# A four-layer graph network: first layer finished span by span, and batch norm and layer norm behind it in 13 chunks

**Trace summary.** One profiled execution on the slowest core, in us unless ns is written; L12 is line 12 of the kernel. 1 busy time (PEld: TensorE's weight loads), 2 busy tenths in 40 slices (PEclk: granted clock), 3 DMA queues, 4 the chain that ended last, 5 costly groups with the idle time before them and its releaser, 6 DMA issues.

```text
span 8880.7 us, 172234 instructions
## 1 busy us (share of the span) xinstructions
PE 6754.8 (76%) x30696; PEld 5315.9 (60%) x30696; DVE 3824.2 (43%) x15951; ACT 1707.8 (19%) x5850; POOL 6169.3 (69%) x6458
## 2 busy tenths in 40 slices
PE   5577777777768777777776666666666999999999
PEld 3466666666645555555554444444444888888887
DVE  4555555555653333333333333333333444444444
ACT  0233333333300000000000011100001222222222
POOL 2377777777604777777776777777776777777776
PEclk9999999999985555555555555555555555555555
DMA  2122222222202222222222222222222222222222
GB/s 66 49 63 63 63 63 63 62 64 63 62 15 73 64 63 63 63 63 63 63 63 61 70 69 70 70 70 70 69 69 66 80 79 80 79 79 80 79 79 72
DMA packets 544316, 592.05 MB, mean 67 GB/s; under 512 B 241889, under 2 KB 427353, under 8 KB 543674
## 3 DMA queue, kind: packets, MB, share of 16 engines
q0 software_dynamic: 206336, 422.99, 17.5%
q1 hardware_dynamic: 240378, 117.17, 5.2%
q10 hardware_dynamic: 96960, 46.41, 2.0%
HBM read 524.53 MB, written 61.32 MB: 66 GB/s over the span
## 4 chain that ended last, share of the span: by engine, by line
PE 46%; POOL 24%; issue 14%; DVE 8%; DMA 5%; DVEq 1%; SPq 1%; ACT 1%; POOLq 0%; ACTq 0%
PE bank L1226 45%; POOL ring L897 24%; DMA ring<-h_table,idx 5%; DVE U L527 1%; DVE U L525 1%; SPq L910 1%; DVE S L451 0%; PE bank L1229 0%; DVEq L262 0%; DVE U L502 0%; DVE U L522 0%; DMA u_table<-CD 0%; PE bank L1377 0%; DVE run_b L565 0%; DVE S L515 0%
## 5 line engine op out<-in xcount | busy, mean ns | idle before, releaser
L897 POOL DMA_INDIRECT ring<-h_table,idx x4836 | 4618.0, 955 | 1998.8 <-issue 1489.2
L1226 PE MATMUL bank<-S,ring 128*128 128x32 f32 x12920 | 3592.7, 407 | 544.0 <-DMA ring<-h_table,idx 449.9
L1226 PEld LDWEIGHTS bank<-S,ring 128*128 128x128 f32 x12920 | 3059.7, 320 | 1047.9 <-issue 813.5
L897 POOL DMA_INDIRECT ring<-a_table,idx x1612 | 1536.4, 953 | 515.1 <-issue 513.6
L1146 ACT ACTIVATE U<-U,eps_c 64x1 f32<-64x1 f32 x606 | 178.4, 294 | 3582.6 <-DVE U L720 3570.4
L1226 PE MATMUL bank<-S,CD 64*128 64x128 f32 x3224 | 834.2, 437 | 19.4 <-DMA S<-b_table 10.1
L1226 PE MATMUL bank<-S,ones 128*1 128x32 f32 x3224 | 426.4, 224 | 500.1 <-DMA ring<-h_table,idx 411.4
L1226 PEld LDWEIGHTS bank<-S,CD 64*128 64x128 f32 x3224 | 716.9, 325 | 100.0 <-issue 87.0
L451 DVE TENSOR_TENSOR S<-iota,dloc 128x128 f32<-128x128 f32 (+1 forms) x1615 | 469.3, 291 | 544.2 <-PE bank L1226 283.2
L1117 ACT ACTIVATE U<-U 128x139 f32<-128x139 f32 x1624 | 496.1, 307 | 442.2 <-DVE U L502 442.0
L1226 PEld LDWEIGHTS bank<-S,ones 128*1 128x1 f32 x3224 | 149.4, 81 | 620.6 <-issue 542.2
(11 more groups left out here) (205 smaller groups left out, 6858.0 us busy)
## 6 DMA issues: line engine op xcount, KB each, us to landing
ring<-h_table,idx POOLq DMA_INDIRECT x4836
CD<-in_ea_rows SPq DMA_DIRECT2D x403, 64.0 KB
ring<-a_table,idx POOLq DMA_INDIRECT x1612
U<-u_table SPq DMA_DIRECT2D x1218, 8.7 KB
xh_table<-U ACTq DMA_DIRECT2D x202, 64.0 KB
U<-xh_table SPq DMA_DIRECT2D x202, 64.0 KB
U<-in_ea_cols SPq DMA_DIRECT2D x58, 154.0 KB
ea_rows<-in_ea_cols SPq DMA_DIRECT2D x58, 154.0 KB
```

The lines of the kernel that those rows point to most:

```text
L897: g.indirect_dma_start(out=ring[:, c, j, :], out_offset=None, in_=tables[l][:, :], in_offset=bass.IndirectOffsetOnAxis(ap=idx[:, p, k:k + ...
L1226: return nc.tensor.matmul(to, l_, r_, start=start, stop=stop)
```

**Old kernel.**

- median of 3 runs: 8864.56 us (8864.18 to 8864.88)
- profiled execution, its time: 8882.5 us
- profiled execution, its span: 8880.7 us
- PE busy: 6754.8 us (76%)
- PEld (weight load) busy: 5315.9 us (60%)
- POOL busy: 6169.3 us (69%)
- DVE busy: 3824.2 us (43%)
- ACT busy: 1707.8 us (19%)
- mean granted TensorE clock: 0.647

**Computes.**

```python
h = relu(layernorm(x))                       # layer 0: attention
alpha = (q[dst] * (k[src] + e)).sum(-1) * scale
ex = exp(alpha - segment_max(alpha, dst)[dst])
w = ex / segment_sum(ex, dst)[dst]
out = segment_sum((v[src] + e) * w[:, None], dst) + h @ Wskip.T + bskip
r = relu(out)
x = x + gamma * (r - r.mean(0)) * rsqrt(r.var(0) + eps) + beta   # batch norm
h = relu(layernorm(x))                       # layer 1: mean of neighbours
x = x + h @ W_self + b_self + (segment_sum(h[src], dst) / deg) @ W_neigh
# layer 2: weighted sums of h[src]; layer 3: an MLP on (h[src], h[dst], edge_attr)
```

**Modification.** In layer 0 each superstep n now also completes a span of 224 nodes whose sums were closed by superstep n-1: VectorE copies 224 columns of A and C aside (`stage0`), TensorE multiplies them by Wv and spreads the denominators over 128 partitions (`span`), VectorE divides, adds the skip term and applies relu (`divide0`, `finish0`). The result stays transposed, feature by partition, so batch norm is a statistic along the free axis. The softmax of a superstep is issued on VectorE ahead of the last addition. The skip term is now one product of 250 columns in a node step, with its bias added on the way out. Behind layer 0, batch norm, residual and layer norm go in 13 chunks of up to 512 nodes over ScalarE, TensorE and VectorE, and each chunk's h is stored as it is ready. The self term is computed in 13 chunks after that, while the gathers of layer 1 may begin. The edge weights of layer 2 are loaded per superstep of 28 tiles and no longer at once.

```diff
@@ VectorE, preparation
-  v.tensor_scalar(R[0:NPT, bass.ds(n * 2 * F, 2 * F)], bk[2][0:NPT, 0:2 * F], 1.0, None, ALU.mult).then_inc(m["yout"], 1)
+  v.tensor_scalar(R[:, bass.ds(n * 2 * NPT, 2 * NPT)], bk[2][:, 0:2 * NPT], bskip_c[:, 0:1], None, ALU.add).then_inc(m["yout"], 1)
@@ TensorE, preparation
-  for k in range(2):
-      to = bk[2][0:NPT, k * F:(k + 1) * F]
-      mul(to, st4[:, s_, k * NPT:(k + 1) * NPT], WskT[:, :], stop=False)
-      last = mul(to, ones[0:1, 0:NPT], bskip[:, :], start=False)
-  last.then_inc(m["skip"], 1)
+  mul(bk[2][:, 0:2 * NPT], WskT[:, :], st4[:, s_, :]).then_inc(m["skip"], 1)
@@ VectorE, layer 0
+  def stage0(j, base=None):
+      at = bass.ds(span_base(eng, j, base), FW0)
+      if FEW_:
+          eng.wait_ge(added[0], after(NW * PIECE * j))
+      v.tensor_scalar(fa0, A[:, at], 1.0, None, ALU.mult)
+      v.tensor_scalar(fd0[0:EP, :], C[0:EP, at], 1.0, None, ALU.mult).then_inc(fin0["st"], 1)
+  def divide0(j, b_):
+      eng.wait_ge(fin0["y"], j + 1)
+      link(v.reciprocal(frc0, b_[:, W0 + FW0:W0 + 2 * FW0]))
+      link(v.tensor_tensor(fy0, b_[:, W0:W0 + FW0], frc0, ALU.mult))
+  def finish0(j, base=None):
+      at = bass.ds(span_base(eng, j, base), FW0)
+      link(v.tensor_tensor(fy0, fy0, R[:, at], ALU.add))
+      v.tensor_scalar(OT[:, at], fy0, 0.0, None, ALU.max).then_inc(fin0["o"], 1)
   def rescale(i, c, q):
       eng.wait_ge(ex_ready, after(2 * i + q))
+      if FEW_:
+          eng.wait_ge(fin0["st"], 2 * i + q)
...
               if add:
+                  if FEW_ and k == 1:
+                      divide0(2 * i + q - 1, bank[4 + before % 2])
                   accumulate(0, i, before + k - 1, mm2, C, EP, regs)
+                  if FEW_ and k == 1:
+                      finish0(2 * i + q - 1)
...
+          if a:
+              softmax(i, q)
           if b:
               accumulate(0, i, before + PIECE - 1, mm2, C, EP)
-          if a:
-              softmax(i, q)
+              if FEW_:
+                  stage0(2 * i + q)
@@ TensorE, layer 0
+  def span(j, b_):
+      when(fin0["st"], j + 1, eng, "pe")
+      y, den = b_[:, W0:W0 + FW0], b_[:, W0 + FW0:W0 + 2 * FW0]
+      mul(y, WvT[:, 0:P], fa0, stop=False)
+      mul(y, bv_weT[:, 0:P], fd0[0:EP, :], start=False)
+      mul(den, den_sel[:, :], fd0[0:EP, :]).then_inc(fin0["y"], 1)
-  def sums(l, i, c, ready, of, mat, second):
+  def sums(l, i, c, ready, of, mat, second, with_span=None):
       n = i * BODY + c
+      when(added[l], after(NW * (n - 1)), eng, "pe")
+      if with_span is not None:
+          span(with_span, bank[4 + c % 2])
       when(ready, after(n + 1), eng, "pe")
-      when(added[l], after(NW * (n - 1)), eng, "pe")
@@ VectorE, behind layer 0 (before: 25 node steps, nine passes over all nodes, 25 node steps, three clears)
+  for k, o in enumerate(range(0, N, 512)):
+      last = v.bn_stats(bst[:, k, :], OT[:, o:min(o + 512, N)])
+  link(last)
+  v.bn_aggr(bmv, bst).then_inc(bn["var"], 1)
+  eng.wait_ge(bn["sd"], 1)
+  link(v.reciprocal(bsc, bsd))
+  link(v.tensor_tensor(bsc, bsc, g0_c[:, :], ALU.mult))
+  link(v.tensor_scalar(bsh, bmv[:, 0:1], -1.0, bsc, ALU.mult, ALU.mult))
+  v.tensor_tensor(bsh, bsh, be0_c[:, :], ALU.add).then_inc(bn["ready"], 1)
...
+  for c, (t0, t1) in enumerate(CHUNKS):
+      n, cols = height(c), slice(t0 * F, t1 * F)
+      eng.wait_ge(bn["turned"], c + 1)
+      eng.wait_ge(x0_in[c // 3], 16)
+      v.tensor_tensor(A[0:n, cols], bank[c % 4][0:n, 0:(t1 - t0) * F], A[0:n, cols], ALU.add).then_inc(bn["x1"], 1)
+      eng.wait_ge(bn["x1"], c + 1)
+      for k in range(t0, t1):
+          last = v.bn_stats(t6[0:n, k, :], A[0:n, k * F:(k + 1) * F])
+      link(last)
+      for k in range(t0, t1):
+          last = v.bn_aggr(tmv[0:n, k, :], t6[0:n, k, :])
+      last.then_inc(bn["lnvar"], 1)
+      if c:
+          normed(c - 1)        # 1/sd and -mean/sd of a chunk
...
+  for c, (t0, t1) in enumerate(CHUNKS):     # self term
+      n, cols = height(c), slice(t0 * F, t1 * F)
+      eng.wait_ge(own["y"], c + 1)
+      link(v.tensor_tensor(A[0:n, cols], bank[6 + c % 2][0:n, 0:(t1 - t0) * F], A[0:n, cols], ALU.add))
+      x1 = wide(A)[0:n, t0:t1, :]
+      v.tensor_tensor(x1, x1, bself[0:n, :].unsqueeze(1).to_broadcast([n, t1 - t0, F]), ALU.add).then_inc(own["p1"], 1)
@@ ScalarE, behind layer 0
+  def shifted(c):              # batch norm's scale and shift, ahead of the turn
+      a.activation(OT[:, at], OT[:, at], ACT.Identity, scale=bsc, bias=bsh).then_inc(bn["y"], 1)
+  def rectified(c):            # h of a chunk, tile by tile
+      for k in range(*CHUNKS[c]):
+          last = a.activation(R[0:n, k * F:(k + 1) * F], A[0:n, k * F:(k + 1) * F], ACT.Relu,
+                              scale=trs[0:n, k:k + 1], bias=tnb[0:n, k:k + 1])
...
@@ GpSimd
-  if l == 1:
-      eng.wait_ge(x_loaded, 32)
-      g.tensor_tensor(rows(U), rows(U), be0[0:NPT, :].unsqueeze(1).to_broadcast([NPT, NTL, F]), ALU.add).then_inc(with_beta, 1)
-  eng.wait_ge(h_stored, 16 * (l + 1))
+  eng.wait_ge(h_stored, 16 * (1 + l * len(CHUNKS)))
@@ SyncE
+  for c, (t0, t1) in enumerate(CHUNKS):
+      eng.wait_ge(bn["h1"], c + 1)
+      load(by_chunk(h1_table, t0, t1), wide(R)[0:height(c), t0:t1, :], h_stored)
+  for c, (t0, t1) in enumerate(CHUNKS):
+      eng.wait_ge(own["p1"], c + 1)
+      load(by_chunk(p1_table, t0, t1), wide(A)[0:height(c), t0:t1, :], p_stored)
...
+  if l == 2:
+      if not (isinstance(i, int) and i == 0):
+          eng.wait_ge(onehot[2], after((2 * i + p - 1) * PIECE))
+      load(wr[:, p, :], d["weight_cols"][:, bass.ds((2 * i + p) * ST, ST)], wt_in[p])
```

More of the change, by code:

```diff
@@ L30 @@
 BIG = 1e30
+TINY = 1e-30
 ALPHA = 0.05
@@ L45 @@
 PAD_DST = 2 * N
+FW0 = PIECE * 32
+NS = NB // PIECE
+FN0_ANY = -(-N // FW0)
+W0 = FEW[1]
+TILES = -(-N // P)
+CHUNKS = [(k, min(TILES, k + TB)) for k in range(0, TILES, TB)]
 class Tally:
@@ L92, in program @@
         C = CD[:, 0:NCOL]
-        D = CD[0:E0 + 1, NCOL:]
+        OT = CD[:, NCOL:]
+        D = CD[0:2, NCOL:]
+        deg = CD[0:1, 0:NCOL]
         u_rows = CD[0:NPT, 0:NTL * 3 * UC // 2].bitcast(bf16)
@@ L97, in rows, with wide, height @@
             return buf[0:NPT, :].rearrange("p (t f) -> p t f", f=F)
+        def wide(buf):
+            return buf[:, 0:TILES * F].rearrange("p (t f) -> p t f", f=F)
+        def height(c):
+            return min(P, N - CHUNKS[c][0] * P)
         ring = sb("ring", [P, BODY, TB, F])
@@ L142, in program @@
         bq_c = sb("bq_c", [P, 1])
-        g0, be0 = (sb(n, [P, P]) for n in ("g0", "be0"))
-        g3, be3, b1 = (sb(n, [P, P]) for n in ("g3", "be3", "b1"))
-        bskip, btwo, bself = (sb(n, [1, P]) for n in ("bskip", "btwo", "bself"))
+        g0_c, be0_c, bskip_c = (sb(n, [P, 1]) for n in ("g0_c", "be0_c", "bskip_c"))
+        g3, be3, b1, bself = (sb(n, [P, P]) for n in ("g3", "be3", "b1", "bself"))
+        btwo = sb("btwo", [1, P])
         b2_c = sb("b2_c", [P, 1])
@@ L153, in program @@
         st2 = sb("st2", [P, 2, 2 * NPT])
-        st3 = sb("st3", [EP, 2, 2 * NPT])
         st4 = sb("st4", [P, 2, 2 * NPT])
-        rc = sb("rc", [P, 2, 2])
-        mean_bc, scale_bc, tmp_bc = (ring[:, k, 0, :] for k in range(3))
+        wr = sb("wr", [P, 2, ST])
+        base_w0 = sb("base_w0", [1, NS + 1], i32)
+        den_sel = sb("den_sel", [EP, P])
         off = [NT + 8]
@@ L188, in program @@
         fsd, frs, fnb, frc = (in_U(SLOTS)[0:FW, :] for _ in range(4))
+        off[0] = 0
+        fa0, fd0, fy0, frc0 = (in_U(FW0) for _ in range(4))
+        bst = in_U(6 * len(CHUNKS)).rearrange("p (k f) -> p k f", f=6)
+        bmv, bsc, bsh, bsd = in_U(2), in_U(1), in_U(1), in_U(1)
+        t6 = in_U(6 * TILES).rearrange("p (t f) -> p t f", f=6)
+        tmv = in_U(2 * TILES).rearrange("p (t f) -> p t f", f=2)
+        tsd, trs, tnb = (in_U(TILES) for _ in range(3))
+        assert off[0] <= NT + 8
+        off[0] = NT + 8
+        hTc = in_U(2 * TB * P).rearrange("p (k f) -> p k f", k=2)
         bank = [ctx.enter_context(nc.psum_tensor(f"bank{k}", [P, 512], fp32)) for k in range(8)]
@@ L208, in program @@
             sem(n) for n in ("h_ready", "h_stored", "u_stored", "var_ready", "sd_ready", "prepared"))
-        node = {l: {n: sem(f"prep{l}_{n}") for n in names} for l, names in {
-            0: ("st", "T", "hT", "q", "qs", "y", "skip", "parts", "yout"), 1: ("st", "T", "hT", "q", "qs")}.items()}
-        last0 = {n: sem("finish0_" + n) for n in ("st", "y", "qs", "yout")}
+        node = {n: sem("prep0_" + n) for n in ("st", "T", "hT", "q", "qs", "y", "skip", "parts", "yout")}
+        fin0 = {n: sem("finish0_" + n) for n in ("st", "y", "o")}
+        bn = {n: sem("bn_" + n) for n in ("var", "sd", "ready", "y", "turned", "x1", "lnvar", "lnsd", "nb", "h1")}
+        own = {n: sem("own_" + n) for n in ("T", "hT", "y", "p1")}
         fin = {l: {n: sem(f"finish{l}_{n}") for n in names} for l, names in {
@@ L216, in program @@
         tables_ready, p_stored = sem("tables_ready"), sem("p_stored")
```

(190 more changed lines are left out.)

80 lines of the change are left out of this document (38 added, 42 removed).

**Effect.** The kernel now needs 1.1% less time.

The changed kernel takes 8772.28 us (8771.59 to 8772.86), against 8864.72 us for the kernel before in the same session: ratio 0.9894, 95% interval 0.9881 to 0.9906. That is 92 us or 1.1% less; 227 us or 2.6% less were forecast.

What follows compares the result with a forecast made beforehand. Layer 0 was taken as bound by a PE and DVE chain, the stretch behind it by whole-array passes without gathers. 8864.6 - 34 (preparation) - 239 (between layers) + 46 (supersteps) = 8638 us, between 8560 and 8715 us.

Steps and rivals of the forecast that it cites:

- Node preparation: Layer 0's preparation steps, 25 times: one wide skip product replaces eight instructions, 1.36 us less each, some 34 us saved.
- The stretch between the layers: Last node steps to layer 1's first gather: 308.7 us shrinks to an estimated 70 us, some 239 us saved.
- The superstep: Layer 0's loop, 57 times: gains and added work net to +0.8 us each, some 46 us lost.
- Putting the softmax ahead of the last addition of sums: Layer 0's superstep: the softmax's setup of 1.7 us goes under PE's sums.
- Staging (copying a span's sums aside) and register loads: Layer 0's superstep, ahead of the rescaling: adds 0.9 us.
- Division, finishing and TensorE's products: Second group of layer 0's superstep: reciprocal, product, two finishing passes and PE's span stall about 1.6 us.
- The reciprocal: Second group of layer 0's superstep: 224 columns take 1.7 us, scaled from 0.96 us for 128.
- The later layers and the clock: Layers 1 to 3, waiting mostly for gathers or PE, hardly touched; between the layers the clock falls as before.

**Why the forecast had the direction and missed the size.**

The time fell because the stretch between layer 0's last sums and the 57th gather of layer 1 shrank by 184.5 us and node preparation by 39.9 us, while layer 0's loop grew by 122.4 us; the stages behind gave 7.7 us. The forecast of 8638 us against 8772.28 us missed by two terms: the stretch between the layers by 54 us and the loop by 76 us. Preparation and the later layers gave 14 us more than forecast; the stages are those of the profiled executions, which lie 109.7 us apart where the medians lie 92 us apart.

**Node preparation: right.** The forecast was 34 us less, because eight of twelve instructions for the skip term become one wide product. It was 39.9 us less, a step of 5.25 us in place of 6.99 us: 1.74 us a step where 1.36 us were forecast. VectorE stands on the chain of waits now, but kept up.

**The stretch between the layers: wrong by 54 us.** The forecast took the gather at 2812.16 us in the chain of waits for layer 1's first and expected the first one some 70 us behind the loop in the changed kernel. That gather is the 57th, and the ring holds 56: in the kernel before GpSimd began at 2698.93 us, under the self term's node steps, filled the ring and stood for 43.28 us, until the clears and loads behind these steps were done. The changed kernel reaches its first gather 53.5 us behind the loop (2586.00 to 2639.52 us), sooner than forecast, but then the ring has to fill for 70.7 us with nothing ahead of it to hide it. So 124.2 us against 308.7 us, and 184.5 us saved and not 239 us. The kernel before without the self term's 105 us of node steps shows it directly: its time falls by a ratio of 0.9957 only, its 57th gather comes 42.1 us earlier and its first no earlier. Moving those steps under the ring's filling could be worth no more than that wait; the rest of the saving is the first gather, 53.5 us behind the loop where it was 195.5 us.

**The superstep: wrong by 76 us.** The forecast was 0.8 us more in each; 2.14 us more were measured (37.91 to 40.05 us), 122 us in the loop. Term by term:

- Putting the softmax ahead of the last addition of sums was to give the 1.7 us of its setup. That setup does leave the stretch from the softmax's transposition to the exponentials, which fell from 7.64 to 5.99 us. What was overlooked is where the addition goes: into the joint between softmax and rescaling, on VectorE, with the register load that it needs, where before there was nothing to do but wait for the exponentials. With the spans' work out of the loop this exchange of softmax and addition gives 0.90 us a superstep (37.91 to 37.01 us); with it in the loop, undoing the exchange costs 0.33 us. The forecast put nothing for the addition in its new place: this is the largest miss, and it was a missing term, not a wrong duration.
- Staging (copying a span's sums aside) and register loads ahead of the rescaling were to cost 0.9 us. Taking the staging out gives 1.30 us.
- Division, finishing and TensorE's products were to stall 1.6 us. Taking division and finishing out gives 1.62 us, taking the products out 0.18 us: they stand where TensorE would wait for the weighted one-hots anyway.

Without the spans' work the superstep is 3.04 us shorter, where the forecast had 2.5 us for it; so 0.80 us of the 1.34 us missed is the exchange of softmax and addition, and 0.54 us the spans' work. In the old order of softmax and addition the spans' work costs 2.47 us, and then the exchange has the whole miss. The terms do not add exactly, since the staging and the products hold up the same first sums: without the staging these wait for the products.

**The reciprocal: right.** 1.7 us were scaled from 128 columns; 224 columns take 1.55 us, four times the 0.39 us of a product over the same columns.

The Trainium skill, in "VectorE: DVE Perf Modes", section "First, the fixed hardware budget", says that a reciprocal runs as an iterated divide on two slices with a repeat count of 8. The trace agrees only in that the reciprocal is the longer, by those two durations; no run here shows the slices.

**The later layers and the clock: right.** The granted clock fell from 1.0 to 0.5 (2.4 to 1.2 GHz) in the changed kernel too, within 2640 to 2680 us (mean 0.70 there), with TensorE busy for 19.2 of the 40 us before. The layers behind it took 7.7 us less, a thousandth of their time.

That leaves the plan of the change itself. Finishing spans inside the superstep costs 3.04 us in each of 57, some 173 us. The same kernel with the spans done one after the other behind the loop takes a ratio of 0.9859 to the kernel before, against 0.9894 for the change. There a span costs 6.1 us, twice as much, but 28 spans of 224 nodes are enough, 171.5 us: the loop needs one for each superstep, and the changed kernel's trace has 59 divisions of 224 columns. The 25 node steps of the kernel before took 73.0 us for the same work. Their denominators lay one node to a partition, and one reciprocal of 0.17 us served 250 nodes; the transposed span spreads them over 128 partitions, and one of 1.55 us serves 224.

What paid, by the traces, was the new form of batch norm, layer norm and self term behind that work (from the end of the node steps or of the last span to the 57th gather 235.7 us before and 117.5 us after), and the wide skip product. No run has the old node steps together with the chunks, so what that would give is open.

**What to carry to other kernels.**

Before a row in the chain of waits is called the first of its kind, look at the engine's own timeline: a chain shows only what ended last, and a ring that has been filling under other work is not in it. When an operation is moved out of a wait, ask into which gap it goes and who reads what stands behind it there; a gap that looks empty at the joint of two steps may be the only place where the next step's first operation could start at once. Work spread over an engine that waits one microsecond per group has one microsecond per group of room, and 2.6 us of passes in a single group overrun it. And before work goes into a loop, count how often the loop does it: here it is half as dear there and done twice as often.

**What the runs showed of the hardware that was not expected.**

Supersteps come in two lengths, 36.04 and 39.79 us before, 37.66 and 42.44 us after. The long ones are those whose joint holds the end of VectorE's loop: there the rescaling starts 6.8 us behind the exponentials in the changed kernel, against 2.2 us in the other joints, and the profile shows the difference as issue time (5.43 us ahead of one rescaling of the changed kernel, at 1488.76 us). It is there in the kernel before as well (4.0 against 0.2 us). The branch that closes the loop is short in the changed kernel's trace:

```profile
L701 DVEq COMPARE_BRANCH  x28: 55/63/63, 360.9 to 2524.0; - x28
```

Of VectorE's sequencer records (DVEq) the next one comes 3.06 us behind the branch that ends at 1482.95 us, and there is a second gap of 1.55 us before the rescaling. The queue that the page lists as `q14 instruction` begins two transfers of 8 KB in this time, at 1484.24 and 1486.62 us. From 400 to 2450 us two such transfers begin between VectorE's last operation and the rescaling in each joint with the loop's end (27 before, 26 after), and none in any other joint. So the pause comes with transfers of instructions; that they are its cause was not tested, as no run took the loop's end away.

The Trainium skill, in "Advanced Engine Details and Errata", section "Control Flow Timing", gives about 108 ns for a compare-and-branch. The trace has a median of 63 ns, and the loop's end costs 3.7 us in the kernel before and 4.6 us in the changed one, so the branch alone cannot be what is measured.
